# An FFN with two low-rank expert layers: x by F as seven products of quarters instead of eight, with sums ahead of them and behind them

## The edit

x is cut into quarters (512 tokens by 256 features: A11, A12, A21, A22), and F into quarters of 256 by H = 394 columns (the left half is columns 0 to 393, the right half 392 to 785, so two columns are in both). Eight products of quarters become seven (p1 to p7), each of 4 tiles x 2 blocks x 3 terms, from sums of the quarters (S1 to S4, T1 to T4). Ahead of the products stand these sums and their high and low parts, behind them the sums c11, u2, u3, c21 and those that make the output's columns. The first 118 output columns (XO) lie in the left half, the other 394 in the right. GpSimd and ScalarE each move eight squares of a group, where it was four and twelve. The low-rank products of tiles 0 to 3 are split into left and right columns. Some buffers share their place in SBUF. `minus` is a subtraction that writes the low part.

```diff
...
+    H = NF // 2 + NF // 2 % 2
+    XO = O - H
+    CUT = H - N1
+    PART = [(0, CUT), (N2 + O - H, N2 + O)]
+    LOADED = [(0, CUT), (CUT, N2 + O)]
...
+        top_k, low_k = slice(0, K // 2), slice(K // 2, K)
+        A11, A12 = xT_sb[:, top_k, 0:HT], xT_sb[:, low_k, 0:HT]
+        A21, A22 = xT_sb[:, top_k, HT:2 * HT], xT_sb[:, low_k, HT:2 * HT]
+        S3, S4, S1 = A11, A12, A21
+        s3_lo, s4_lo = sums_lo[:, top_k, 0:HT], sums_lo[:, low_k, 0:HT]
+        s1_lo, a22_lo = sums_lo[:, top_k, HT:2 * HT], sums_lo[:, low_k, HT:2 * HT]
+        s3_hi = s4_hi = s34_hi
+        u2_sb, p5_sb = F_left, p1_sb
+        hwT, hwT_hi, hwT_lo = hgT, flat(s34_hi[:, :, :]), flat(s1_hi[:, :, :])
+        G_hi, G_lo = (flat(s2_hi[:, :, :])[:, i * O:(i + 1) * O] for i in range(2))
+        B2T_hi, B2T_lo = (flat(s2_lo[:, :, :])[:, i * O:(i + 1) * O] for i in range(2))
+        hg = hw = gated
+        hg_sq = hw_sq = squares
...
-        Y2_BANK = [0, 1]
-        OUT_BANK = [4, 5, 6, 7, 2, 3, 0]
+        G_BANK = [0, 1]
+        Y2_BANK = [2, 3]
+        LEFT_BANK = 0
+        LORA_BANK = [4, 5, 6, 7, 1, 2, 0]
         HALF = O // 2
-        HALF_BANK = [1, OUT_BANK[0]]
+        HALF_BANK = [3, 4]
...
+        ON_ACT = [(a, b) for a in range(QUARTERS // 2) for b in range(QUARTERS)]
+        ON_POOL = [(a, b) for a in range(QUARTERS // 2, QUARTERS) for b in range(QUARTERS)]
...
+            pool.wait_ge(ld_b1, 16)
+            nc.gpsimd.tensor_copy(B1_hi[:, :, :], B1_sb[:, :, :]).then_inc(b1_hi, 1)
+            pool.wait_ge(b1_hi, 1)
+            minus(B1_lo[:, :, :], B1_sb[:, :, :], B1_hi[:, :, :]).then_inc(b1_lo, 1)
+            pool.wait_ge(s2_set, 1)
+            nc.gpsimd.tensor_tensor(S4, A12, S2[:, :, :], ALU.subtract).then_inc(s4_set, 1)
+            pool.wait_ge(t2_set, 1)
+            nc.gpsimd.tensor_tensor(T4[:, :, :], F_left[:, low_k, :], T2[:, :, :], ALU.subtract).then_inc(t4_set, 1)
+            nc.gpsimd.tensor_tensor(S1, A21, A22, ALU.add).then_inc(s1_set, 1)
+            pool.wait_ge(t4_set, 1)
+            pool.wait_ge(t4_hi_set, 1)
+            minus(t4_lo[:, :, :], T4[:, :, :], t4_hi[:, :, :]).then_inc(t4_lo_set, 1)
+            for p in range(PAIRS):
+                pool.wait_ge(p1_sc, p + 1)
+                pool.wait_ge(p6_sc, p + 1)
+                nc.gpsimd.tensor_tensor(u2_sb[:, p, :], u2_sb[:, p, :], p1_sb[:, p, :], ALU.add).then_inc(u2_set, 1)
+            for p in range(PAIRS):
+                pool.wait_ge(u2_set, p + 1)
+                pool.wait_ge(p7_sc, p + 1)
+                nc.gpsimd.tensor_tensor(u3_sb[:, p, :], u3_sb[:, p, :], u2_sb[:, p, :], ALU.add).then_inc(u3_set, 1)
+            pool.wait_ge(ld_b, 16)
+            pool.wait_ge(c11_set, PAIRS)
+            nc.gpsimd.tensor_tensor(out_sb[:, 0:PAIRS, 0:XO], c_left[:, 0:PAIRS, NX:NX + XO], over_tiles(slice(0, XO)),
+                                    ALU.add).then_inc(s11_set, 1)
+            move_squares(hg_sq_set, hg_sq, hgT, hg_on_pool, 0, s11_set, 1)
+            pool.wait_ge(b22_hi_set, 1)
+            minus(b22_lo[:, :, :], F_right[:, low_k, :], b22_hi[:, :, :]).then_inc(b22_lo_set, 1)
+            pool.wait_ge(ld_b2, 16)
+            pool.wait_ge(p6_mm, PAIRS)
+            nc.gpsimd.tensor_copy(B2T_hi, B2T_sb[:, :]).then_inc(b2_hi, 1)
+            pool.wait_ge(b2_hi, 1)
+            minus(B2T_lo, B2T_sb[:, :], B2T_hi).then_inc(b2_lo, 1)
+            move_squares(hg_sq_set, hg_sq, hgT, hg_on_pool, 1, b2_lo, 1)
+            pool.wait_ge(c21_set, PAIRS)
+            nc.gpsimd.tensor_tensor(out_sb[:, PAIRS:T, 0:XO], c_left[:, PAIRS:T, NX:NX + XO], over_tiles(slice(0, XO)),
+                                    ALU.add).then_inc(s21_set, 1)
...
+            for p in range(PAIRS):
+                biased_p5(p)
+            move_squares(hw_sq_set, hw_sq, hwT, hw_on_pool, 0, p5_biased, PAIRS)
+            for p in range(PAIRS):
+                out_right_first(p)
+            out_right_second(0)
+            move_squares(hw_sq_set, hw_sq, hwT, hw_on_pool, 1, s22_set, 1)
+            for p in range(1, PAIRS):
+                out_right_second(p)
...
+                copy(left_hi[:, k, N1:H], bank[F_BANK[0][k]][:, 0:CUT]).then_inc(f_hi, 1)
+                copy(F_left[:, k, N1:H], bank[F_BANK[0][k]][:, 0:CUT]).then_inc(left_sc, 1)
+            act.wait_ge(w_lo, Q + 1)
+            for k in range(K):
+                act.wait_ge(f_mm, K + k + 1)
+                copy(F_right[:, k, :], bank[F_BANK[1][k]][:, 0:H]).then_inc(right_sc, 1)
...
+            keep(p1_mm, p1_sb, 0, 0, p1_sc)
+            high(s2_set, s2_hi[:, :, :], S2[:, :, :], s2_hi_set)
+            keep(p1_mm, p1_sb, 1, 0, p1_sc)
+            high(s3_set, s3_hi[:, :, :], S3, s3_hi_set)
+            keep(p1_mm, p1_sb, 2, 0, p1_sc)
+            keep(p1_mm, p1_sb, 3, 0, p1_sc)
+            high(t4_set, t4_hi[:, :, :], T4[:, :, :], t4_hi_set)
+            act.wait_ge(ld_x[2], 16)
+            act.wait_ge(ld_x[3], 16)
+            copy(a22_hi[:, :, :], A22).then_inc(a22_hi_set, 1)
+            high(t3_set, t3_hi[:, :, :], T3[:, :, :], t3_hi_set)
+            for p in range(PAIRS):
+                keep(p6_mm, u2_sb, p, 0, p6_sc)
+            act.wait_ge(p6_mm, PAIRS)
+            copy(b22_hi[:, :, :], F_right[:, low_k, :]).then_inc(b22_hi_set, 1)
+            keep(p7_mm, u3_sb, 0, PAIRS, p7_sc)
             exp_gap(0)
+            for p in range(1, PAIRS):
+                keep(p7_mm, u3_sb, p, PAIRS, p7_sc)
+            high(t1_set, t1_hi[:, :, :], T1[:, :, :], t1_hi_set)
+            high(s1_set, s1_hi[:, :, :], S1, s1_hi_set)
+            act.wait_ge(p7_mm, PAIRS)
+            high(s4_set, s4_hi[:, :, :], S4, s4_hi_set)
+            move_hg(0, ON_ACT)
+            hgT_high(0)
 
             act.wait_ge(g_mm, 1)
             copy(G_narrow[:, :], bank[G_BANK[0]][:, 0:N2]).then_inc(gn_sc, 1)
...
+            copy(G_hi[:, 0:XO], bank[G_BANK[0]][:, N2:N2 + XO]).then_inc(g_hi, 1)
+            exp_gap(1)
             act.wait_ge(g_mm, 2)
...
+            copy(G_hi[:, XO:O], bank[G_BANK[1]][:, 0:H]).then_inc(g_hi, 1)
+            act.wait_ge(u2_set, PAIRS)
+            act.wait_ge(c11_set, PAIRS)
+            for p in range(PAIRS - 1):
+                keep(p5_mm, p5_sb, p, PAIRS, p5_sc)
+            move_hg(1, ON_ACT[:QUARTERS])
+            keep(p5_mm, p5_sb, PAIRS - 1, PAIRS, p5_sc)
             exp_shifted(0)
...
+            move_hg(1, ON_ACT[QUARTERS:])
             hgT_high(1)
...
+            move_hw(0, ON_ACT[:QUARTERS])
             exp_shifted(1)
...
+            move_hw(0, ON_ACT[QUARTERS:])
             hwT_high(0)
...
+            def pair_product(p, at, a_hi, a_lo, b_hi, b_lo, first, last):
+                terms = []
+                for k in range(K // 2):
+                    terms += three(a_hi[:, k, tok(p)], a_lo[:, k, tok(p)], b_hi[:, k, :], b_lo[:, k, :])
+                return product(bank[at + p][:, 0:H], terms, first=first, last=last)
...
+            for p in range(PAIRS):
+                pe.wait_ge(x_lo, p // TC + 1)
+                if p == 0:
+                    pe.wait_ge(m1_lo, 1)
+                    pe.wait_ge(f_lo, K // 2)
+                pe.wait_ge(left_sc, p + 1)
+                pair_product(p, 0, xa_hi[:, top_k, :], xa_lo[:, top_k, :], left_hi[:, top_k, :], left_lo[:, top_k, :],
+                             True, True).then_inc(p1_mm, 1)
+            pe.wait_ge(f_lo, K)
+            for p in range(PAIRS):
+                pe.wait_ge(right_sc, p + 1)
+                pair_product(p, PAIRS, xa_hi[:, low_k, :], xa_lo[:, low_k, :], left_hi[:, low_k, :], left_lo[:, low_k, :],
+                             True, True).then_inc(p2_mm, 1)
+            pe.wait_ge(s2_lo_set, 1)
+            pe.wait_ge(t2_lo_set, 1)
+            for p in range(PAIRS):
+                pe.wait_ge(p1_sc, p + 1)
+                pair_product(p, 0, s2_hi[:, :, :], s2_lo[:, :, :], t2_hi[:, :, :], t2_lo[:, :, :], True, True).then_inc(p6_mm, 1)
+            pe.wait_ge(s3_lo_set, 1)
+            pe.wait_ge(t3_lo_set, 1)
+            for p in range(PAIRS):
+                pe.wait_ge(c11_set, p + 1)
+                pair_product(p, PAIRS, s3_hi[:, :, :], s3_lo, t3_hi[:, :, :], t3_lo[:, :, :], True, True).then_inc(p7_mm, 1)
+            pe.wait_ge(a22_lo_set, 1)
+            pe.wait_ge(t4_lo_set, 1)
+            for p in range(PAIRS):
+                pe.wait_ge(p6_sc, p + 1)
+                pair_product(p, 0, a22_hi[:, :, :], a22_lo, t4_hi[:, :, :], t4_lo[:, :, :], True, True).then_inc(p4_mm, 1)
+            pe.wait_ge(b1_lo, 1)
+            for (a, b), n in zip(PART, G_BANK):
+                pe.wait_ge(c21_set, n + 1)
                 terms = []
...
+                for q in range(Q):
+                    terms += three(B1_hi[:, q, :], B1_lo[:, q, :], M2T_hi[:, q, a:b], M2T_lo[:, q, a:b])
+                product(bank[n][:, 0:b - a], terms).then_inc(g_mm, 1)
+            pe.wait_ge(s1_lo_set, 1)
+            pe.wait_ge(t1_lo_set, 1)
+            for p in range(PAIRS):
```

(227 more changed lines are left out.)

160 lines of the change are left out of this document (57 added, 103 removed).

## The program it belongs to

```python
def _L0_cond_ref(x, language_ids, W, Wr, A, B):
    base = einsum('btd,od->bto', x, W)
    logits = einsum('btd,ed->bte', x, Wr) + one_hot(language_ids) * 5.0
    topw, topi = top_k(logits, 2)
    gates = sum(one_hot(topi, 8) * softmax(topw)[..., None], axis=-2)
    h = einsum('btd,erd->bter', x, A)
    return base + 2.0 * einsum('bter,bte,eor->bto', h, gates, B)

def _L0_ffn_ref(x, W_base, b_base, W_gate, W_thr, b_thr, A, B):
    base = einsum('bsd,od->bso', x, W_base) + b_base
    adapted = softmax(xf @ W_gate.T) - sigmoid(xf @ W_thr.T + b_thr) * 0.125
    weights = adapted * (adapted >= 0)
    weights = weights / where(sum(weights) == 0, 1, sum(weights))
    h = einsum('nd,erd->ner', xf, A)
    return base + 2.0 * einsum('ner,ne,eor->no', h, weights, B)

return x + _L0_ffn_ref(_L0_cond_ref(x, itok, ...), ...)
```

## Baseline

| | |
|---|---|
| time, median of 3 runs | 73.98 us (73.49 to 74.18) |
| time of the profiled execution | 73.82 us, span 72.5 us, granted TensorE clock 1.000 |
| TensorE busy | 69.5 us (96%), 415 matmuls |
| VectorE busy | 44.8 us (62%), 126 instructions |
| ScalarE busy | 33.6 us (46%), 89 instructions |
| GpSimd busy | 10.7 us (15%), 27 instructions |
| forming F (L401) on the chain that ended last | 15.48 us, from 4.21 us |
| x by F, G and lora (L386) on that chain | 67.2% of the span |
| last TensorE work on that chain ends | 70.28 us |

### One profiled run, no edit

The page is one execution under the profiler, slowest core; times in us unless marked ns, Lnnn a source line. Parts: engine busy times, 40 slices in busy tenths (PEclk is TensorE's granted clock), DMA queues, the critical chain, the costliest instruction groups (busy, mean ns, idle before and its releaser), DMA issues.

```text
span 72.5 us, 1215 instructions
## 1 busy us (share of the span) xinstructions
PE 69.5 (96%) x415; PEld 63.3 (87%) x415; DVE 44.8 (62%) x126; ACT 33.6 (46%) x89; POOL 10.7 (15%) x27
## 2 busy tenths in 40 slices
PE   5999999999999999999999999999999999999970
PEld 5679999999999999999988888898888888998860
DVE  2168896872770698895078995897694067303380
ACT  5143564643936820538992089739927960000000
POOL 2200000000997000006000060023007100000000
DMA  0889999999100000000000000000000013730356
GB/s 7 229 279 358 378 368 371 351 342 319 67 0 0 0 0 0 0 14 0 0 5 0 0 0 0 0 0 0 0 0 0 9 41 125 268 145 0 145 200 234
DMA packets 6389, 7.71 MB, mean 106 GB/s; under 512 B 752, under 2 KB 4592, under 8 KB 6384
## 3 DMA queue, kind: packets, MB, share of 16 engines
q1 hardware_dynamic: 6384, 7.65, 31.5%
HBM read 5.55 MB, written 2.10 MB: 105 GB/s over the span
## 4 chain that ended last, share of the span: by engine, by line
PE 96%; DVE 1%; issue 0%
PE bank L386 67%; PE bank L401 21%; PE bank L491 3%; PE bank L396 3%; PE bank L408 2%; DVE xT_sb L755 1%
## 5 line engine op out<-in xcount | busy, mean ns | idle before, releaser
L386 PE MATMUL bank<-F_hi,xT_hi 128*128 128x274 f32 (+2 forms) x68 | 22.6, 332 | 0.0
L386 PE MATMUL bank<-F_lo,xT_hi 128*128 128x274 f32 (+2 forms) x68 | 22.4, 330 | 0.0
L386 PE MATMUL bank<-F_hi,xT_lo 128*128 128x274 f32 (+2 forms) x68 | 22.4, 330 | 0.0
L386 PEld LDWEIGHTS bank<-F_hi,xT_lo 128*128 128x128 f32 x68 | 12.8, 188 | 1.1
L386 PEld LDWEIGHTS bank<-F_lo,xT_hi 128*128 128x128 f32 x68 | 12.8, 189 | 1.0
L386 PEld LDWEIGHTS bank<-F_hi,xT_hi 128*128 128x128 f32 x68 | 12.8, 188 | 1.0
L729 DVE TENSOR_TENSOR xT_sb<-bank,b_sb 128x512 f32<-128x512 f32 x7 | 4.8, 690 | 8.3 <-PE bank L386 8.2
L401 PE MATMUL bank<-M2T_hi,W_lo 128*128 128x240 f32 (+1 forms) x32 | 9.4, 321 | 0.0
L282 ACT COPY hgT<-W_sb 32x128 f32<-32x128 f32 x24 | 7.1, 297 | 4.1 <-DVE W_sb L668 3.5
L282 ACT COPY M2T_sb<-W_sb 32x128 f32<-32x128 f32 x24 | 7.1, 297 | 3.8 <-DVE W_sb L668 3.2
L401 PE MATMUL bank<-M2T_lo,W_hi 128*128 128x240 f32 (+1 forms) x32 | 8.7, 325 | 0.0
(11 more groups left out here) (89 smaller groups left out, 94.1 us busy)
## 6 DMA issues: line engine op xcount, KB each, us to landing
xT_sb<-in_xT_dram SPq DMA_DIRECT2D x4, 512.0 KB, 6.9
out_dram<-xT_sb SPq DMA_DIRECT2D x7, 256.0 KB, 2.0
W_sb<-in_W_dram SPq DMA_DIRECT2D x4, 256.0 KB, 4.0
M2T_sb<-in_M2T_dram SPq DMA_DIRECT2D x4, 205.0 KB, 4.3
M2T_sb<-in_M2T_dram SPq DMA_DIRECT2D x4, 120.0 KB, 3.9
M1T_sb<-in_M1T_dram SPq DMA_DIRECT2D x1, 272.0 KB, 5.6
B_sb<-in_B_dram SPq DMA_DIRECT2D x1, 256.0 KB, 8.3
B2T_sb<-in_B2T_dram SPq DMA_DIRECT2D x1, 256.0 KB, 5.5
```

The costliest lines, as they stand in the source:

```text
L386: mm = nc.tensor.matmul(dst, lhsT, rhs, start=first and n == 0, stop=last and n == len(terms) - 1)
```

## A guess before measuring

TensorE was taken to bound the kernel from 2.7 to 70.3 us. Minus 3.8 us of its work, plus 4.2 of waits, plus 1.1 of longer tail gave 75.4; contention added about 0.6: 76.0 us, range 73.2 to 79.5.

## On the chip

Run time went up by 40.2%.

The changed kernel takes 103.34 us (102.91 to 103.92, four runs) against 73.73 us (73.26 to 74.18, four runs): 1.402 times as long, 95% interval 1.389 to 1.415.

The account below looks back on a forecast made before the run.

Parts of the forecast that it names:

- the contention between VectorE and GpSimd: Where both engines run at once: operations seem to be slowed, adding about 0.6 us to the forecast time.
- about as many sums as VectorE's five: GpSimd's added work: as many sums and splits as VectorE's five sums and more splits, at 1.30 us for 512.
- What TensorE saves on x by F: Products of x by F on TensorE: 66,192 columns instead of 75,456, the 9,264 fewer worth 4.2 us.
- The waits of the late gate chains: TensorE after its products near 55.2 us: waits 1.7 us for G_lo, then 2.5 us for the first hwT_lo.
- just in time until c21: VectorE up to the seventh product: c21 near 41 us, where G wants to begin, with next to no slack.
- The price per column: TensorE's products: 0.44 ns a column in those of 512 columns, 0.46 ns in the mixed stretch.
- The split low-rank products: Low-rank products of the first four tiles on TensorE: splitting them gives back about 0.4 us of the saving.

## Review

### Why the prediction was wrong

It forecast 76.0 us, 2 us slower than before; the kernel takes 103.3 us against 73.7 us, 29.6 us slower. The direction held; the size is off by more than ten times, and one term of the sum, the contention between VectorE and GpSimd, is two thirds of it.

That term was priced from a cast on GpSimd in the kernel before, which began at 20.09 us and took 1.61 us where another of its shape took 0.62. This operation of VectorE ran beside it:

```profile
19.67 1.55 DVE L576 TENSOR_TENSOR xT_lo<-xT_sb,xT_hi 128x1024 fp32r<-128x1024 f32 x1 [0.38 <-ACT xT_hi L282]
```

- **Contention between VectorE and GpSimd, put at 0.6 us, is the main cause.** GpSimd's added sums read SBUF, and while one runs, an operation of VectorE with two inputs in SBUF (some with one, such as TENSOR_SCALAR) does not get done until it ends. VectorE's steps of 0.19 us took 1.0 us, the length of a sum. VectorE's busy time rose from 44.8 to 82.7 us; some 25 us of that are operations held, the rest is the change's own work on VectorE. With GpSimd filling the same places with a constant instead, still busy for 45 us, the changed kernel took 82.98 us, 20.4 of the 29.6 us less. In the kernel before, 18 additions of 128 x 512 on GpSimd, on scratch tiles that nobody reads, raised the time from 73.8 to 86.8 us; with fills in their place it took 74.75 us. The forecast also took GpSimd to get about as many sums as VectorE's five; it got 27 operations, and its busy time went from 10.7 to 54.3 us. In the row that the price came from, GpSimd's cast lost 1.0 us and VectorE's operation 0.3 us (1.55 us where others of its shape took 1.22). It was read as operations being somewhat slowed when both engines run, not as two engines taking turns; there the larger loss fell on GpSimd, which had time to spare, here it falls on the engine with the chain. The Trainium skill, SBUF — State Buffer, section "Who interferes with whom", states it: "A DVE instruction with two SBUF inputs contends with a GpSimd instruction that reads SBUF", not with one that only writes it. The traces agree in both halves: 1.12 us beside additions, 0.19 us beside fills. The same section of the Trainium skill has TENSOR_REDUCE on trn2 and, outside the two-port modes, operations with at most one input in SBUF free of this, and the trace agrees for a reduction (0.19 us) and for a sum with one input in PSUM (0.56 us for 394 columns).
- **What TensorE saves on x by F was right.** 9,264 fewer columns were put at 4.2 us. A product of 394 columns takes 0.18 us where TensorE runs freely, so 168 of them take 30.2 us; the 204 that they replace took 34.1 us. Saved: 3.9 us, never seen in the time.
- **The waits of the late gate chains had the right places and, without the contention, about the right sum; what they wait for comes later than forecast.** The forecast had TensorE wait 1.7 us for G_lo and 2.5 us for the first hwT_lo. With fills in place of GpSimd's sums, where VectorE is nearly undisturbed, it waits 1.1 and 3.25 us there. But all comes later: G starts at 42.9 us, not near 41, and TensorE goes on with hwT_lo at 64.9 us, where the forecast had about 61.7 (55.2 + 1.7 + 2.3 of products + 2.5). With GpSimd's fills cut short the ratio to the kernel before stayed at 1.124, so GpSimd's lateness is not the reason. In the changed kernel itself these two waits are 3.3 and 5.6 us, and two came on top that the forecast had at nothing, as it took VectorE to be just in time until c21: 3.8 us for s2_lo and 5.8 us for c21 (0.7 us each with the fills).
- **The clock was not in the sum.** The price per column assumed that it stays at 1.00. After the three longest waits (3.8, 5.8 and 5.6 us) the granted clock was at 0.5, that is 1.2 GHz, and its mean was 0.883: a product of 394 columns took 0.33 us after the wait for s2_lo. This is most of why TensorE's busy time rose from 69.5 to 77.4 us with less work. It follows from the waits: with products put into the wait for hwT_lo in the kernel with fills, the clock stayed at 1.00 and the tail took 9.7 instead of 12.9 us. Of these 3.2 us, 0.9 us reached the time against the kernel before on the same chip, which one run each does not part from noise.
- **The split low-rank products cost more than the 0.4 us given.** A product of 118 columns takes 0.11 us in a stream of them at the higher clock, where columns alone would give 0.05. Low-rank products sum to 12.5 us (24 x 0.18 + 24 x 0.11 + 18 x 0.227 + 12 x 0.12) against 11.0: 1.5 us.

So about 20 of the 30 us are the reads of GpSimd, with what they set off (waits, and the low clock after them). The other 9 us are the difference between the kernel with fills and the kernel before, in TensorE's time: it is idle for 10.6 instead of 3.0 us (4.4 us of waits for G_lo and the first hwT_lo, 2.3 us of smaller waits, and an end of 3.2 instead of 2.3 us after the last product) and busy for 71.0 instead of 69.5 us (3.2 us of low clock in the tail and 1.5 us of split products more, 3.9 us saved, 0.7 us not placed). Only the low clock was taken out by a run, and GpSimd's lateness was shown to have no part; the rest is read from the trace and was not tested alone.

### What to carry to other kernels

GpSimd is not a free second VectorE: before moving float32 work there, count the operations of VectorE with two SBUF inputs that will run beside it, and charge each of them up to the length of the GpSimd operation, if VectorE is or may come on the chain: here 37 us of work on GpSimd added some 25 us to VectorE, and 25 us of idle additions added 12 us. An engine at 62% busy, with chains of short dependent steps, has no room for that. Saving 3.9 of TensorE's 69.5 us is worth having only if its operands stay ready, since a long idle stretch can be paid twice, as the wait and as the low clock after it (0.5 here behind waits of 3.1 to 5.8 us, though not behind one of 3.3 us).

### What the runs showed of the hardware that was not expected

- A fill on GpSimd does hold some operations of VectorE with one input: beside fills, a cast of 128 x 788 from SBUF took 1.20 us instead of 0.57 us, and TENSOR_SCALAR steps up to 0.55 us instead of 0.18. The Trainium skill, SBUF — State Buffer, section "Who interferes with whom", says that copies, casts and tensor_scalar can enter a mode that uses both ports and then contend with GpSimd; these rows agree.
- It goes both ways: among GpSimd's 32 moves of a square, mostly 0.29 us, two took 1.13 and 1.17 us, begun while VectorE was in an operation of 1.18 and 1.31 us.
- A product of 118 columns took 0.11 us at the higher clock and 0.21 us at the lower, in both cases twice what its columns would take at the price a column of those of 394, which took 0.18 and 0.33 us.
